# Token blocks: squares stored tile by tile, centring and squares a step later, variances between the widening halves, residual ahead of the taps

**Trace summary.** How to read it: one execution, slowest core, us unless ns; L and a number is a source line. 1 busy time by engine, 2 the same in 40 slices (tenths; PEclk the granted TensorE clock), 3 DMA queues, 4 the chain that set the end, 5 groups by cost and what they waited for, 6 DMA issues and landing times. The chain is left out here.

```text
span 1852.5 us, 21965 instructions
## 1 busy us (share of the span) xinstructions
PE 1466.9 (79%) x7148; PEld 1058.5 (57%) x7148; DVE 1080.4 (58%) x2344; ACT 757.4 (41%) x1509; POOL 869.5 (47%) x685
## 2 busy tenths in 40 slices
PE   3799999999995999486579984577875139999993
PEld 2567777676663454354556663576775117777772
DVE  4887777777634897588823332588887403333331
ACT  0265555555544776231523321344533113333331
POOL 6754444444442222100058885000654737778877
PEclk9878888888887898598689997898988559999997
DMA  7721111111100121493045544010311125554432
GB/s 64 71 53 35 36 37 36 36 37 35 35 23 1 34 57 46 89 175 50 12 100 97 90 87 76 9 35 26 92 45 44 65 78 84 83 79 71 72 51 24
DMA packets 178463, 105.09 MB, mean 57 GB/s; under 512 B 50853, under 2 KB 166850, under 8 KB 178370
## 3 DMA queue, kind: packets, MB, share of 16 engines
q1 hardware_dynamic: 137922, 74.17, 16.7%
q0 software_dynamic: 40448, 29.78, 13.4%
HBM read 58.60 MB, written 48.12 MB: 58 GB/s over the span
## 5 line engine op out<-in xcount | busy, mean ns | idle before, releaser
L2315 POOL DMA_INDIRECT out_dram<-mo_yo,mo_ids x160 | 250.2, 1564 | 93.8 <-issue 54.7
L256 DVE SCALAR_TENSOR_TENSOR cnx_y<-top_hT,tok_cw,cnx_y 128x1012 f32<-128x1012 f32 (+2 forms) x192 | 257.4, 1380 | 27.9 <-ACT cnx_y L337 23.0
L1834 POOL DMA_INDIRECT table<-att_rows,att_sloti x128 | 128.1, 1001 | 221.7 <-DVE att_rows L2047 183.9
L2330 ACT ACTIVATE mo_hs<-mo_psh,mo_b 128x512 f32<-128x512 f32 x160 | 109.9, 687 | 187.8 <-PE mo_psh L2382 187.8
L471 PE MATMUL cnx_psw<-cnx_yn,tok_w 128*128 128x512 f32 x256 | 169.0, 797 | 1.7 <-ACT cnx_gl L360 1.7
L2382 PE MATMUL mo_psh<-mo_xT,mo_w 128*128 128x512 f32 x320 | 147.5, 604 | 8.3 <-issue 3.5
L2393 PE MATMUL mo_pso<-mo_w,mo_hs 128*128 128x128 f32 x1280 | 149.6, 275 | 1.2 <-DVE mo_yo L2350 1.2
L2393 PEld LDWEIGHTS mo_pso<-mo_w,mo_hs 128*128 128x128 f32 x1280 | 146.2, 192 | 1.9 <-DVE mo_yo L2350 1.4
L1464 POOL DMA_INDIRECT moe_xg<-xrows,top_idx x64 | 62.0, 968 | 173.6 <-POOLq L42 150.6
L458 PEld LDWEIGHTS cnx_psst<-top_mean,cnx_ysq 128*128 128x128 f32 x512 | 126.2, 332 | 18.1 <-ACT cnx_ysq L343 8.4
L411 POOL TENSOR_TENSOR cnx_rs<-cnx_st,top_nhalf 128x8 f32<-128x8 f32 x32 | 52.6, 1644 | 177.6 <-ACT cnx_st L348 177.6
(11 more groups left out here) (399 smaller groups left out, 2980.0 us busy)
## 6 DMA issues: line engine op xcount, KB each, us to landing
cnx_inv<-inv SPq DMA_DIRECT2D x32, 512.0 KB, 3.7
table<-sel_empty SPq DMA_DIRECT2D x8, 1370.0 KB, 23.8
mo_xg<-table SPq DMA_DIRECT2D x40, 274.0 KB, 3.1
moe_w<-L_ffn_w_dram SPq DMA_DIRECT2D x32, 256.0 KB
ybuf<-lru_ho SPq DMA_DIRECT2D x8, 512.0 KB, 3.2
xrows<-lru_x SPq DMA_DIRECT2D x8, 512.0 KB, 3.3
att_h<-ybuf SPq DMA_DIRECT2D x8, 512.0 KB, 5.1
out_dram<-att_h SPq DMA_DIRECT2D x8, 512.0 KB, 3.2
```

What stands on the lines that cost most here:

```text
L256: last = dve.scalar_tensor_tensor(dst[:, :, a:b], src[:, :, a + o:b + o], w["cw"][:, n // NU, t:t + 1], dst[:, :, a:b], ALU.mult, ALU.add)
L1834: pool.indirect_dma_start(table, bass.IndirectOffsetOnAxis(ap=sloti[:, m % 2, q, t:t + 1], axis=0), rows_out[:, m % 2, t, :], None).then_i ...
L2315: pool.indirect_dma_start(out, bass.IndirectOffsetOnAxis(ap=ids[:, i, t:t + 1], axis=0), yo[:, p.u, t, :], None, bounds_check=T - 1, oob_i ...
L2330: act.activation(hs[:, p.u, m, :], psh[:, m, :], ACT.Gelu, bias=b1[:, p.e, m:m + 1])\
```

**Timings so far.**

| what | value |
|---|---|
| median of 3 runs | 1856.39 us (1853.41 to 1860.21) |
| profiled execution, its own time | 1854.25 us |
| its span in the trace | 1852.5 us |
| granted TensorE clock, mean of the span | 0.866 |
| busy: PE / weight loads (PEld) / DVE / ACT / POOL | 1466.9 / 1058.5 / 1080.4 / 757.4 / 869.5 us |
| weight loads of the variances (L458), whole span | 512 loads, 126.2 us, 332 ns each |
| taps (L256), whole span | 192 operations, 257.4 us, 1380 ns each |

**Reference program.**

```python
def _layernorm(x, g, b, eps=1e-06):
    mu = jnp.mean(x, axis=-1, keepdims=True)
    var = jnp.mean(jnp.square(x - mu), axis=-1, keepdims=True)
    return (x - mu) * jax.lax.rsqrt(var + eps) * g + b
def _grn(x, w, b):
    g = jnp.sqrt(jnp.sum(x * x, axis=1, keepdims=True))
    norm = g / (jnp.mean(g, axis=-1, keepdims=True) + 1e-06)
    return w * (x * norm) + b + x
def _block(x, cw, cb, lg, lb, W1, B1, gw, gb, W2, B2):
    identity = x
    ...                                  # 7 taps along time, per channel, plus cb
    h = _layernorm(h, lg, lb)
    h = jnp.einsum('btc,cd->btd', h, W1) + B1          # 128 -> 256
    h = jax.nn.gelu(h, approximate=False)
    h = _grn(h, gw, gb)
    h = jnp.einsum('btd,dc->btc', h, W2) + B2          # 256 -> 128
    return identity + h
```

**Modification.** ACT writes the squares so that the eight tokens groups q*8+t lie together, 128 columns for each t, and the variances' weight loads read 128 neighbouring columns. Centring and squares of unit n-1, until now the last of step n, are done for unit n-2 near the head of the step (on PE behind the narrowing, on ACT first). On PE the variances go between the two widening halves ahead of the second, and the small means matmul behind it; on ACT `mean_plus` goes behind `middle`. On DVE the residual goes ahead of the taps. One wait at the end of the pipeline moves by a step.

```diff
@@ DVE
             def step(n):
                 norm(n - 4)
+                residual(n - 7)
                 taps(n, n - 1)
-                residual(n - 7)
                 scales(n - 5)
                 position(n + 2)
@@ ACT
                     act.wait_ge(S["cent"], n + 1)
-                    act.activation(ysq[:, n % 2, :], ps_c[:, :], ACT.Square).then_inc(S["sq"], 1)
+                    act.activation(ysq[:, n % 2, :].rearrange("p (t q) -> p q t", t=UT), ps_c[:, :].rearrange("p (q t) -> p q t", t=UT),
+                                   ACT.Square).then_inc(S["sq"], 1)
@@
             def step(n):
+                deviations(n - 2)
                 hidden(n - 4, 0, "w0", "gelu0")
                 variances(n - 2)
-                mean_plus(n - 5)
                 squares(n - 4, 0)
                 middle(n + 1)
+                mean_plus(n - 5)
                 hidden(n - 4, 1, "w1", "gelu1")
                 squares(n - 4, 1)
-                deviations(n - 1)
@@ PE
                     pe.wait_ge(S["sq"], n + 1)
-                    tokens = ysq[:, n % 2, :].rearrange("p (q t) -> p q t", t=UT)
                     for t in range(UT):
-                        last = pe.matmul(ps_st[:, t:t + 1], tokens[:, :, t], k["mean"][:, 0:1],
+                        last = pe.matmul(ps_st[:, t:t + 1], ysq[:, n % 2, t * P:(t + 1) * P], k["mean"][:, 0:1],
                                          start=True, stop=True)
@@
             def step(n):
                 narrow(n - 7)
+                center(n - 2)
                 widen(n - 4, 0, "w0")
                 variances(n - 2)
+                widen(n - 4, 1, "w1")
                 means(n - 5)
                 embedded(n + 2)
-                widen(n - 4, 1, "w1")
-                center(n - 1)
@@
-                if n == NALL:
+                if n == NALL + 1:
                     pe.wait_ge(S["sq"], NALL)
                     recurrent["turns"](pe)
```

**Outcome.** Run time went down by 3.7%.

The changed kernel takes 1789.67 us (median of 4 runs, 1783.74 to 1791.47) against 1857.35 us before (4 runs); the ratio is 0.963, with a 95% interval of 0.960 to 0.966. That is 67.7 us less. All of it comes from the token blocks: the last narrowing of the stage ended at 557.93 + 3.69 = 561.6 us in the trace of before and ends at 490.38 + 3.69 = 494.1 us now, 67.5 us earlier. What follows it took 1290.9 us of the span before and takes 1294.6 us now.

The account below looks back on a forecast made before the run. The prediction took PE to bound the kernel before and DVE after: 11.5 us of work plus waits, 12.4 us a step against 15.0, saving 75 us over 29 steps. It forecast 1781 us, between 1758 and 1812.

Parts of the forecast that it names:

- the main gain: On PE, the variances' 16 strided weight loads, 3.73 us at full clock, would take about 1.9 us, 1.8 less.
- The price of the loads: On PE, four means records with contiguous weights take 0.50 us, about 0.12 us each, putting the variances at about 1.9 us.
- The clock: On PE, the widening half behind variances and means takes 3.37 instead of 1.88 us; such falls would become rarer, not vanish.
- DVE as the bound: DVE would become the bound, with 11.5 us of work a step, 8.2 of it taps, and 12.4 us with waits.
- a few tenths: Allowance for waits on top of DVE's 11.5 us of work, giving an estimated step of 12.4 us.
- The scattered store: On ACT, a square of about 4 us instead of 1.0 delays variances: 15.5 us a step, 1871 us; slower had chance 0.04.
- The order: On PE, splitting variances from means makes clock falls rarer; DVE's taps stop waiting for `middle` (17.4 us idle in 20 steps).
- The sum: Over the full-load steps, 12.4 us a step instead of 15.0: 2.6 us times 29 steps is 75 us.

**Why the prediction was right.**

**The main cause.** The gain comes from the variances' weight loads, which now read 128 neighbouring columns. With the store and the loads alone changed and the old order kept, the kernel took 1782.3 us (ratio 0.958, against 0.963 for the whole change); with the new order alone it took 1851.0 us (0.9955). The prediction had put the main gain there and was right. It also expected DVE to become the bound and the new order to pay a good part, and there it was wrong (below).

**The price of the loads.** The prediction took about 0.12 us for each of 16 loads from the means matmul, which loads contiguous weights and moves hardly any columns, and so 1.9 us for the variances instead of 3.73. The trace of the changed kernel shows 1.81 us from the start of the variances to the start of what follows, where it was 3.59. A nearby row with the same shape of work priced the new operation to within 0.1 us.

**The clock.** The prediction expected the clock's falls behind the variances to become rarer, not to vanish. In fact they went from every step to two steps in three. Summed from PE's rows at full clock, a step needed 3.46 (narrowing) + 3 x 1.72 (centring, two widening halves) + 3.59 + 0.44 (means) = 12.65 us before and took 15.0; it needs 11.47 now, with its later start behind the square, and takes 12.58. So the falls cost 2.4 us a step before and 1.1 us now, and that 1.3 us is as large a part of the gain as the 1.2 us of shorter work. The length of the variances is enough to cause the falls: in a kernel whose clock never fell from 200 to 400 us, issuing them twice from contiguous weights brought the clock to 0.85 and the time to 1862.0 us, no better than the kernel before. It is not all that decides, since the changed kernel and that one have variances of nearly the same length (1.81 and 1.70 us), and only the changed kernel's clock falls.

**Where it was wrong: DVE as the bound.** The prediction put 12.4 us a step down to DVE becoming the bound, with 11.5 us of work and "a few tenths" of waits, which are in fact 0.9 us in its sum. This step failed. In the changed kernel DVE does not bound: it has 10.4 us of work in a step and sits idle for 18.0 us in 200 until PE has done the narrowing, while PE is busy for 97%. The 12.58 us are PE's: 10.95 of work and start-up at full clock, 0.52 for the later start behind the square, 1.1 for the falls. PE's work at full clock was priced well (11.2 us predicted), but that 12.58 lies so near 12.4 is partly luck. DVE did become the bound when the square was made short again by turning its loop round: the clock stayed at full speed, DVE was busy for 191.8 of 200 us, and a step took 11.38 us, 10.9 of them DVE's work. Even there the predicted 11.5 and 12.4 us were too much.

**The scattered store.** The prediction kept this as the way to a slower kernel, with a square of about 4 us, and put nothing for it into the sum. The square did grow, from 1005 to 1984 ns, and PE waits 0.36 us for it in each step. The scattered write had a large price: with the same layout written in a row and gathered from PSUM instead, the square took 1024 ns, the wait and the clock's falls vanished, and the kernel took 1758.5 us, 31 us less than the changed kernel. That the wait itself makes the clock fall is not shown: with the layout alone, in the old order, the clock also fell in steps in which PE did not wait for the square.

**The order.** The prediction credited the order with a cheaper clock, from variances and means standing apart, and with taps that no longer wait for `middle` (ACT's first tap of a unit, which DVE's taps add to). The first fell, for this kernel: with the means put back right behind the variances it took 1787.3 us, the same. Of the second, the wait is gone from the trace, but on PE's path it was worth little: the order alone gave about 7 us, and on top of the new layout it gave nothing that these runs can show. Inside the new order the residual's place does matter: with it behind the taps the kernel took 1826.5 us, as taps, residual, `middle`, `mean_plus` (ACT's small step behind the means), scales and norm became one chain over DVE and ACT of 13.90 us.

**The sum.** About 2.4 us less in a step, over some 28 steps of full load, is close to the 67.7 us of the medians; the prediction had 2.6 us over 29 steps, 75 us.

**What to carry to other kernels.**

Where a matmul moves few columns, its weight load can be the cost, as here, so look at the stride at which the stationary operand is read, and price the contiguous load from a matmul in the same trace that already has one. A rearrangement can often be paid on either side of the operation that makes it: try both, since here the scattered write doubled the square and the scattered read of PSUM cost nothing. And where the granted clock falls behind a certain operation, shortening that operation pays twice. Here a square 1 us shorter also decided whether the clock fell, so look at what the engine waits for just ahead of such an operation, and test it.

**What the runs showed of the hardware.**

A square of 128x1024 fp32 from PSUM to SBUF took 1.00 to 1.02 us with both sides in a row, 1.98 us with neighbouring results written 512 bytes apart, and 1.02 us with operands read 32 bytes apart from PSUM. The Trainium skill, "SBUF — State Buffer", section "Door 1: The DMA port swizzle", says that each SBUF access that crosses to a new line of 16 bytes pays a penalty. The write at 512 bytes (1.98 against 1.00 us) and the weight loads at 32 bytes (332 against 191 ns in the records) agree with that.

DVE's taps, which read two operands from SBUF, and POOL's scaling of the weights lengthen each other when they run side by side: 1528 and 1976 ns on average with the old order and the new layout, 1279 and 1491 ns in the changed kernel, where the second of the two scalings of a step meets no tap. The Trainium skill, "SBUF — State Buffer", section "SBUF: two separate sides", describes the pair of ports that the two engines share as a lock that one instruction holds to its end. The single operations agree with that. With the old order and the new layout, one step reads:

```profile
314.40 1.22 DVE L266 TENSOR_TENSOR cnx_yn<-cnx_y,cnx_inv 128x1024 f32<-128x1024 f32 x1
314.57 1.95 POOL L420 TENSOR_TENSOR cnx_w2s<-tok_w,cnx_gs 128x512 f32<-128x512 f32 x1 [1.91 <-DVE cnx_gs L279]
315.53 2.05 DVE L256 SCALAR_TENSOR_TENSOR cnx_y<-top_hT,tok_cw,cnx_y 128x1012 f32<-128x1012 f32 x1
316.48 2.01 POOL L420 TENSOR_TENSOR cnx_w2s<-tok_w,cnx_gs 128x512 f32<-128x512 f32 x1
317.51 2.05 DVE L256 SCALAR_TENSOR_TENSOR cnx_y<-top_hT,tok_cw,cnx_y 128x1020 f32<-128x1020 f32 x1
```

Each operation ends 0.9 to 1.1 us after the one above it, as if it had stood until that one was done; a scaling that meets neither takes 1.04 us and a tap that meets none 1.27 us in the changed kernel. No run was made to test this.

The granted clock went through a regular pattern from 200 to 400 us of the changed kernel, one step without a fall and two with one, with a wait of 0.36 us for the square and variances of 1.81 us. With the square short it did not fall once in that stretch, with no such wait and variances of 1.70 us. With the old order and the scattered write it fell in two steps of three, also in steps without the wait, where the means follow the variances at once. What decides between these stays open.
